# First edge layer of a graph network: segment sums merged over two tiles, and part of the adding moved into transposes on TensorE

## The diff under test

The second addition is done by DVE for the vector half alone; the first 128 columns of all four partial sums are transposed and added on PE. The dots with W2 no longer go through weights that were folded with the output weights ahead of time, but are multiplied with W2 itself (padded to 128 columns) and accumulated onto the transposes, in `fold`. In `messages` two of four matmuls go. Hits are searched for an even tile over its own and the next tile's 256 targets, so an edge of the even tile whose node occurs again in the odd one is summed there; `sums` of an odd tile has two matmuls. A scatter of an odd tile no longer waits for that of its even tile. `out` has eight buffers, `msg` four, `sum4` two.

```diff
 # scatter (POOL)
-                need(pool, scattered, 16 * n)
+                if k % 2 == 0:
+                    need(pool, scattered, 16 * n)
...
-                                        out[:, k % 4, :], None, compute_op=ALU.add).then_inc(scattered, 16)
+                                        out[:, k, :], None, compute_op=ALU.add).then_inc(scattered, 16)
 # copy_xd, copy_out (ACT)
-                need(act, msg_ready, n - 3)
+                need(act, tp_ready, n - 3)
...
-                need(act, scattered, 16 * (n - 3))
+                need(act, scattered, 16 * (n - 6 - k % 2))
...
 # add4, add2, find_hits (DVE)
-                need(dve, sum2_done, n)
+                need(dve, tp_ready, n - 1)
...
-                nc.vector.tensor_tensor(sum2[:, k % 2, :, :], sum4[:, 0:2, :], sum4[:, 2:4, :], ALU.add).then_inc(sum2_done, 1)
+                nc.vector.tensor_tensor(sum2[:, k % 2, :, :], sum4[:, k % 2, 0:2, P:], sum4[:, k % 2, 2:4, P:], ALU.add).then_inc(sum2_done, 1)
...
-                nc.vector.scalar_tensor_tensor(hits[:, k, :], target_row[:, c, t * P:(t + 1) * P], to_index[:, c, t:t + 1],
-                                               w["upper"][:, :], ALU.is_equal, ALU.mult, accum_out=seen[:, c, t:t + 1]).then_inc(hit_done, 1)
+                if t % 2 == 0:
+                    nc.vector.scalar_tensor_tensor(pair_hits[:, k // 2, :], target_row[:, c, t * P:(t + 2) * P], to_index[:, c, t:t + 1],
+                                                   w["upper"][:, :], ALU.is_equal, ALU.mult, accum_out=seen[:, c, t:t + 1]).then_inc(hit_done, 1)
+                else:
+                    nc.vector.scalar_tensor_tensor(own_hits[:, k // 2, :], target_row[:, c, t * P:(t + 1) * P], to_index[:, c, t:t + 1],
+                                                   w["upper"][:, 0:P], ALU.is_equal, ALU.mult, accum_out=seen[:, c, t:t + 1]).then_inc(hit_done, 1)
 # messages, sums, fold (PE)
-                nc.tensor.matmul(o, xd[:, k % 4, 2 * P:3 * P], w["l0_w2"][:, 0, :], start=True, stop=False)
-                nc.tensor.matmul(o, xd[:, k % 4, 3 * P:4 * P], w["l0_w2"][:, 1, :], start=False, stop=False)
-                nc.tensor.matmul(o, tpt[:, k % 2, 0:P], w["l0_out_a"][:, :], start=False, stop=False)
+                nc.tensor.matmul(o, tpt[:, k % 2, 0:P], w["l0_out_a"][:, :], start=True, stop=False)
...
-                nc.tensor.matmul(p_out[:, 0:D], hits[:, k, :], msg[:, k % 2, :], start=True, stop=True).then_inc(out_ready, 1)
+                if k % 2 == 0:
+                    nc.tensor.matmul(p_out[:, 0:D], pair_hits[:, k // 2, 0:P], msg[:, k % 4, :], start=True, stop=True).then_inc(out_ready, 1)
+                else:
+                    nc.tensor.matmul(p_out[:, 0:D], pair_hits[:, k // 2, P:], msg[:, (k - 1) % 4, :], start=True, stop=False)
+                    nc.tensor.matmul(p_out[:, 0:D], own_hits[:, k // 2, :], msg[:, k % 4, :], start=False, stop=True).then_inc(out_ready, 1)
...
+                for u in range(4):
+                    nc.tensor.matmul(p_tp[:, 0:P], sum4[:, k % 2, u, 0:P], w["ident"][:, :], start=(u == 0), stop=False, is_transpose=True)
                 for h in range(2):
-                    for u in range(2):
-                        last = nc.tensor.matmul(p_tp[:, h * P:(h + 1) * P], sum2[:, k % 2, u, h * P:(h + 1) * P], w["ident"][:, :],
-                                                start=(u == 0), stop=(u == 1), is_transpose=True)
+                    nc.tensor.matmul(p_tp[:, 0:P], w["l0_w2"][:, h * P:(h + 1) * P], xd[:, k % 4, (2 + h) * P:(3 + h) * P],
+                                     start=False, stop=(h == 1))
+                for u in range(2):
+                    last = nc.tensor.matmul(p_tp[:, P:2 * P], sum2[:, k % 2, u, :], w["ident"][:, :],
+                                            start=(u == 0), stop=(u == 1), is_transpose=True)
```

More of the change, by code:

```diff
@@ L75, in prepare @@
         ident4 = sem("w_ident4")
-        out_folded, mm2, l0_folded = sem("w_out_folded"), sem("w_product2"), sem("w_l0_folded")
+        l0_folded = sem("w_l0_folded")
         zeros_ready, zeroed = sem("zeros_ready"), sem("zeroed")
-        prod = ctx.enter_context(nc.psum_tensor("prod", [P, 5, 512], F32))
+        prod = ctx.enter_context(nc.psum_tensor("prod", [P, 3, 512], F32))
         block = ctx.enter_context(nc.Block(no_gpsimd_drain=True))
@@ L116, in _ @@
                 last = nc.vector.tensor_copy(w[name][:, :], prod[:, k, 0:D])
-            last.then_inc(out_folded, 1)
-            dve.wait_ge(mm2, 1)
-            nc.vector.tensor_copy(w["l0_w2"][:, :, :], prod[:, 3:5, 0:D]).then_inc(l0_folded, 1)
+            last.then_inc(l0_folded, 1)
         @block.tensor
@@ L128, in _ @@
             last.then_inc(mm, 1)
[L129 to L133, removed]
         @block.gpsimd
@@ L145, in _ @@
             pool.affine_select(out=w["upper"][:, :], in_=w["upper"][:, :], compare_op=ALU.is_ge, fill=0.0,
-                               base=0, pattern=[[1, P]], channel_multiplier=-1)
+                               base=0, pattern=[[1, 2 * P]], channel_multiplier=-1)
             pool.iota(w["spare4"][:, :], pattern=[[0, 2], [P, 2]], base=SPARE, channel_multiplier=1)
@@ L168, in edge_layer0 @@
         prod = sb("prod", [P, 2, EB, FW])
-        sum4 = sb("sum4", [P, 4, FW])
-        sum2 = sb("sum2", [P, 2, 2, FW])
+        sum4 = sb("sum4", [P, 2, 4, FW])
+        sum2 = sb("sum2", [P, 2, 2, P])
         tpt = sb("tpt", [P, 2, FW])
-        msg = sb("msg", [P, 2, D])
-        hits = sb("hits", [P, 8, P])
+        msg = sb("msg", [P, 4, D])
+        own_hits = sb("own_hits", [P, 4, P])
+        pair_hits = sb("pair_hits", [P, 4, 2 * P])
         seen = sb("seen", [P, 2, 4])
@@ L177, in edge_layer0 @@
         slot = sb("slot", [P, 2, 4], I32)
-        out = sb("out", [P, 4, D])
+        out = sb("out", [P, 8, D])
         tb = ctx.enter_context(nc.psum_tensor("a_tb", [P, 8, 2 * P], F32))
@@ L208, in turn @@
                     step(i, k)
-            turn(-1)
-            turn(0)
-            with eng.Fori(1, TURNS - 2) as i:
+            for i in range(-1, 2):
+                turn(i)
+            with eng.Fori(2, TURNS - 2) as i:
                 turn(i)
@@ L319, in copy_out @@
                 i, k, n = at
-                need(act, scattered, 16 * (n - 3))
+                need(act, scattered, 16 * (n - 6 - k % 2))
                 act.wait_ge(out_ready, n + 1)
-                nc.scalar.copy(out[:, k % 4, :], p_out[:, 0:D]).then_inc(out_copied, 1)
+                nc.scalar.copy(out[:, k, :], p_out[:, 0:D]).then_inc(out_copied, 1)
             def scale(at):
@@ L350, in copy_msg @@
                 i, k, n = at
-                need(dve, out_ready, n - 1)
+                need(dve, out_ready, n - 2)
                 dve.wait_ge(msg_ready, n + 1)
-                nc.vector.tensor_tensor(msg[:, k % 2, :], p_msg[:, 0:D], w["l0_bias"][:, :], ALU.add).then_inc(msg_copied, 1)
+                nc.vector.tensor_tensor(msg[:, k % 4, :], p_msg[:, 0:D], w["l0_bias"][:, :], ALU.add).then_inc(msg_copied, 1)
             def dot_products(at):
@@ L374, in add4 @@
                 i, k, n = at
-                need(dve, sum2_done, n)
+                need(dve, tp_ready, n - 1)
                 dve.wait_ge(vprod_done, n + 1)
                 dve.wait_ge(scaled, n + 1)
-                nc.vector.tensor_tensor(sum4[:, :, :], prod[:, k % 2, 0:4, :], prod[:, k % 2, 4:8, :], ALU.add).then_inc(sum4_done, 1)
+                nc.vector.tensor_tensor(sum4[:, k % 2, :, :], prod[:, k % 2, 0:4, :], prod[:, k % 2, 4:8, :], ALU.add).then_inc(sum4_done, 1)
             def add2(at):
@@ L404, in find_hits @@
                 c, t = k // 4, k % 4
-                need(dve, out_ready, n - 7)
+                need(dve, out_ready, n - 6)
                 if t == 0:
@@ L1342 @@
     ("l0_wt", (NS, P), (0, 4 * P), 1 / math.sqrt(2.0 * NV * EB)),
-    ("l0_w2_t", (0, NS), (0, EB * NV), 1 / math.sqrt(3.0 * 2.0 * NV * EB)),
+    ("l0_w2", (0, P), (0, 2 * P), 1 / math.sqrt(3.0 * 2.0 * NV * EB)),
 ]
@@ L1371, in build @@
         w["pass_semaphores"] = {name: ctx.enter_context(nc.semaphore("n_" + name)) for name in PASS_SEMAPHORES}
-        for name, shape, dt in (("ident", [P, P], F32), ("zeros", [P, 8 * (D + 2)], F32), ("upper", [P, P], F32), ("spare4", [P, 4], I32),
+        for name, shape, dt in (("ident", [P, P], F32), ("zeros", [P, 8 * (D + 2)], F32), ("upper", [P, 2 * P], F32), ("spare4", [P, 4], I32),
                                 ("mask", [P, 2, 2 * P], F32), ("spare", [P, 2], I32), ("eps", [P, 1], F32), ("ident4", [P, NV], F32),
                                 ("l0_out_a", [P, D], F32), ("l0_out_b", [P, D], F32),
-                                ("l0_bias", [P, D], F32), ("l0_w2", [P, 2, D], F32),
+                                ("l0_bias", [P, D], F32),
                                 ("seen", [P, 2 * PAIRS], F32), ("z_target", [P, 2 * PAIRS], F32), ("slots", [P, 2 * PAIRS], I32)):
@@ L1387, in build @@
```

(5 more changed lines are left out.)

## What the kernel has to compute

```python
xs, xv = x[col][:, :64], x[col][:, 64:].reshape(-1, 32, 3)
es, ev = e[:, :8], e[:, 8:].reshape(-1, 8, 3)
s1 = einsum('ea,eb,abc->ec', xs, es, W1) / sqrt(64 * 8)
s2 = einsum('eai,ebi,abc->ec', xv, ev, W2) / (sqrt(3) * sqrt(32 * 8))
v1 = einsum('ea,ebi,abc->eci', xs, ev, W3) / sqrt(64 * 8)
v2 = einsum('eai,eb,abc->eci', xv, es, W4) / sqrt(32 * 8)
tp = concatenate([(s1 + s2) / sqrt(2), ((v1 + v2) / sqrt(2)).reshape(E, -1)])
messages = tp @ Wm + bm
agg = segment_sum(messages, row, num_segments=50000)
x = layernorm(x + x + concatenate([x, agg]) @ Wu + bu)
```

## The kernel as it stood

| what | before |
|---|---|
| time, median of three runs | 7550.93 us |
| the profiled execution's own time, and its span | 7546.85 us, 7545.2 us |
| busy over the whole span | PE 6340.4 us (84%), DVE 5154.7 (68%), POOL 4634.5 (61%), ACT 3598.7 (48%) |
| stretch 800 to 1200 us, inside the first edge layer | PE 377.91 us, DVE 370.05, ACT 293.05, POOL 241.75 of 400; granted clock 1.00 |
| one second addition of DVE (128x512), 216 tiles of 600 to 1600 us | 692 ns |
| one search for hits of DVE (128x128), same stretch | 343 ns |
| one transposing pass of PE in `fold`, same stretch | 273 ns |

### Profiler output for the unedited kernel

One profiled execution on the slowest core, in us unless ns is written; L12 is line 12 of the kernel. 1 busy time (PEld: TensorE's weight loads), 2 busy tenths in 40 slices (PEclk: granted clock), 3 DMA queues, 4 the chain that ended last, 5 costly groups with the idle time before them and its releaser, 6 DMA issues. The chain is left out here.

```text
span 7545.2 us, 170049 instructions
## 1 busy us (share of the span) xinstructions
PE 6340.4 (84%) x41862; PEld 5322.0 (71%) x41862; DVE 5154.7 (68%) x18665; ACT 3598.7 (48%) x10102; POOL 4634.5 (61%) x3930
## 2 busy tenths in 40 slices
PE   8999999999979888888889888888889888888800
PEld 7788888888868766666678667666778667676700
DVE  4699999999978666666678544444478544444479
ACT  2577777777768422222268422222268322222255
POOL 2466656656522688888832588888832578888821
PEclk9999999999999899998999998999899998898855
DMA  7533333333367444444467544444467444444477
GB/s 259 143 70 73 71 71 71 71 72 71 73 193 256 116 73 72 72 74 72 72 186 254 129 74 74 75 75 73 76 198 256 117 74 74 75 74 75 74 247 272
DMA packets 693121, 866.71 MB, mean 115 GB/s; under 512 B 241146, under 2 KB 481502, under 8 KB 693046
## 3 DMA queue, kind: packets, MB, share of 16 engines
q0 software_dynamic: 363776, 514.66, 34.3%
q1 hardware_dynamic: 328982, 350.86, 16.0%
q10 hardware_dynamic: 288, 0.33, 0.0%
HBM read 446.67 MB, written 418.76 MB: 115 GB/s over the span
## 5 line engine op out<-in xcount | busy, mean ns | idle before, releaser
L770 PE MATMUL c_p_z<-s_c_same_b,s_c_mid 128*128 128x256 f32 x3528 | 1307.8, 458 | 347.7 <-DVE s_c_mid L734 344.2
L623 POOL DMA_INDIRECT base<-s_c_out,s_c_slot x784 | 1288.2, 1643 | 277.8 <-issue 236.3
L651 ACT COPY s_c_zt<-c_p_z 128x768 f32<-128x768 f32 x588 | 470.1, 799 | 2024.8 <-PE c_p_z L771 2024.8
L612 POOL DMA_INDIRECT s_c_rows<-table,s_c_from_index x1176 | 1184.4, 1007 | 373.8 <-issue 353.3
L289 POOL DMA_INDIRECT base<-a_out,a_slot x392 | 647.7, 1652 | 627.1 <-PE a_p_xd L471 459.3
L783 PE MATMUL c_p_out<-w_c_out,s_c_zt 128*128 128x160 f32 (+3 forms) x7056 | 1000.4, 294 | 2.3 <-ACT s_c_out L662 1.7
L770 PEld LDWEIGHTS c_p_z<-s_c_same_b,s_c_mid 128*128 128x128 f32 x3528 | 626.5, 222 | 516.2 <-DVE s_c_mid L734 471.7
L783 PEld LDWEIGHTS c_p_out<-w_c_out,s_c_zt 128*128 128x128 f32 x7056 | 963.0, 204 | 2.9 <-ACT s_c_out L662 2.0
L334 ACT ACTIVATE a_prod<-a_tb,a_attr 128x160 f32<-128x160 f32 x3136 | 938.9, 418 | 16.0 <-PE a_tb L456 15.7
L771 PEld LDWEIGHTS c_p_z<-s_c_same_a,s_c_mid 128*128 128x128 f32 x3528 | 793.4, 225 | 144.6
L1188 PE MATMUL n_p_o<-w_node_a,s_n_xta 128*128 128x256 f32 x2352 | 781.2, 414 | 43.7 <-ACT s_n_tout L1050 35.9
(11 more groups left out here) (146 smaller groups left out, 15388.5 us busy)
## 6 DMA issues: line engine op xcount, KB each, us to landing
s_n_src<-base SPq DMA_DIRECT2D x392, 320.0 KB, 3.2
base<-s_n_bout POOLq DMA_DIRECT2D x294, 320.0 KB, 2.5
table<-s_n_tout POOLq DMA_DIRECT2D x294, 320.0 KB, 3.3
s_c_target_row<-dst_row SPq DMA_DIRECT2D x294, 256.0 KB, 3.0
acc<-w_zeros SPq DMA_DIRECT2D x49, 648.0 KB
s_n_agg<-acc SPq DMA_DIRECT2D x98, 324.0 KB, 3.5
f_src<-x_segments SPq DMA_DIRECT2D x98, 320.0 KB, 4.0
base<-f_bout POOLq DMA_DIRECT2D x98, 320.0 KB, 3.9
```

The costliest lines, as they stand in the source:

```text
L612: pool.indirect_dma_start(rows[:, j, t, :], None, table, bass.IndirectOffsetOnAxis(ap=from_index[:, c, 2 * r + t:2 * r + t + 1], axis=0)). ...
L623: pool.indirect_dma_start(acc, bass.IndirectOffsetOnAxis(ap=slot[:, j % 4, t:t + 1], axis=0), out[:, j % 2, t, :], None, compute_op=ALU.ad ...
L651: nc.scalar.copy(zt[:, j % 2, :, :].rearrange("p k e -> p (k e)"), p_z[j % 2][:, 0:6 * P]).then_inc(z_copied, 1)
L770: nc.tensor.matmul(z, mid[:, s, 1, k, :], same_b[:, s, :], start=True, stop=False)
```

## Measured

Faster: a run takes 0.56% less time than it did.

The changed kernel takes 7509.31 us (median of 5 runs, 7507.52 to 7510.81), the kernel before, run beside it, 7551.61 us. The ratio is 0.9944, 95% interval 0.9929 to 0.9958: 42 us less. The profiled execution took 7509.31 us, with a span of 7507.6 us (before: 7545.2).

What follows compares the result with a forecast made beforehand. The prediction took PE, at 4.49 us a tile, as the bound after the scatters' 4.63: 0.14 us less 0.02 for waits, 0.12 x 392 = 47 us, giving about 7504 us, 8 times in 10 between 7472 and 7542 us.

Steps and rivals of the forecast that it cites:

- Step 1: First edge layer: chained scatters set the pace at 4.63 us a tile; the change removes POOL's 2.73 us wait once in two tiles.
- the step of 4.32 us: Timeline step before the change, 1105.16 to 1109.48, read as having hardly a wait on the scatter.
- Step 2: With the scatter off the path, PE bounds the tile: 4.23 us of its own work before the change, 4.49 us after.
- Step 3: PE's step grows 0.26 to 4.49 us; against 4.63 a tile gains 0.14 less 0.02 for waits, 47 us over 392.
- a loop of products and scaling: Loop in the edge layer's tile, taken to last 4.32 us, below the 4.49 us that PE needs after the change.
- Step 4: End of the first edge layer: the prediction had no term for a drain after the last tile.
- Step 5: Fold: two transposing passes +0.22 us, W2 matmuls +0.44 on PE; DVE loses about 0.33 of the second addition, not the bound.
- The way to the other side: PE's added passes stall, 0.2 us a tile more: step 4.71 us, kernel 7582 us; chance of slower 0.07.

## Looking back

### Why the prediction was right, and where it was not

**The cause of the 42 us.** Before, the pace and the end of the first edge layer were set by a chain on POOL's queue: scatter, two gathers, scatter, and the landing of the first scatter that the second waits for, 9.27 us for two tiles. The change lets the scatter of the odd tile go without the landing of the even one, which ended the chain's hold. Lengthening POOL's queue by one memset for two tiles made the kernel before 114 us slower and the changed one not at all (7506.9 against 7509.3 us). What then came was little in pace, since TensorE took over at 4.57 us a tile (busy 1000 of 1000 us in the profile), and as much again in the drain at the end: between the first and the last scaling 19.5 us were won, between the last scaling and the last scatter 17.8 us (29.0 to 11.2), 1.9 us in the preparation.

The missing wait is not the only thing that loosened the chain. With that one wait put back into the changed kernel it took 7536.4 us, and its trace lost the drain again (28.0 us) but only 3.2 of the 19.5 us of pace. The part of the additions that moved to TensorE (the fold) had shortened the chain too: alone, with every scatter still waiting, it brought two tiles from 9.27 to 9.03 us. So the missing wait is needed for the drain. For the pace it suffices, but most of the gain is there without it, as far as TensorE's 4.57 us lets it come.

**Step 1: the scatters set the pace before, at 4.63 us a tile, and the wait for the even tile's landing is what the change removes.** Right; with the sums merged over two tiles, that wait gone and the second addition left as it was, the kernel took 7486.4 us against 7556.5 beside it. One row was misread on the way: the step of 4.32 us was taken for one with hardly a wait on the scatter, but ACT's copy in it waited nearly as long as in the step before (0.95 us for 1.18):

```profile
1106.73 0.29 ACT L322 COPY a_out<-a_p_out 128x160 f32<-128x160 f32 x1 [0.95 <-DMA base<-a_out,a_slot]
```

**Step 2: then PE sets the pace.** Right: PE has no idle time in the changed kernel's record, and with two transposing passes taken from it and given back to DVE as the whole second addition the time fell to 7474.4 us.

**Step 3: PE's step is 4.49 us, the gain of pace 0.12 x 392 = 47 us.** This is the term that was mis-sized: 19.5 us measured. PE's step is 4.57 us. The added passes cost what their spacing before had said (0.11 us each), but the sum had also 0.11 us from the last transposing pass to the next products, and it is 0.20 us there: the last pass starts at 1110.12, the products at 1110.32, with 0.17 us of "issue" in front of their weight load in every tile. Of a gain of 0.14 us a tile, 0.08 lost is more than half. In most tiles before, this gap was hidden in the wait for the scaling, but in none of 215 was the distance shorter than 0.20 us, and in 60 it was just that. The step of 4.32 us that the prediction read is one of them: from the fold at 1108.95 to the products at 1109.48 are 0.53 us, where the sum had 0.44. So those 4.32 us were PE's own step, 4.23 + 0.09, and not a loop of products and scaling, as the prediction had it; that loop takes 4.20 us in the median of the changed kernel: from the start of the products to the end of the scaling, and 0.14 us to the next products, the shortest distance in the kernel before.

**Step 4, left out: the drain.** The prediction counted only steps in the steady state. The chain that set the pace had a queue in front of it (a result waited 14.7 us in the mean for its scatter, 1.2 us after the change), and this queue was worked off alone after the last tile, in 29 us. Its 17.8 us and the 1.9 us of preparation made up for some seven tenths of the 27.5 us that step 3 lacked. So the time forecast, 7504 us, lies close to 7509.3 in good part by luck: two errors of opposite sign.

**Step 5: the fold's half as cost on PE only.** The prediction priced the fold as +0.12 us on PE and its relief of DVE (0.33 us by its sum, 0.27 measured) as worth nothing. Behind the merging that is nearly so: with the merging alone a tile takes 4.50 us, with the fold on top of it 4.57, and the layer's last scatter starts 29 us later. It is less than 0.12 because TensorE had lost some 0.05 us a tile to waits for DVE without the fold. On the kernel before it is not so: the fold alone made it 53 us faster, as the trace shows a shorter first gather in the chain (1.08 for 1.33 us in the mean), which overlaps less with DVE's multiplication. The two halves are worth 70 and 53 us alone and 42 us together: each loosens the same chain, and the second then only adds work to the next bound.

**The way to the other side**, stalls where transposes and matmuls alternate in one accumulation, did not come: the four passes of W2 are 0.11 us apart between the transposes (1109.57 to 1110.01 for four).

### What to carry to other kernels

Ask of a pacing chain what queue stands in front of it: relieving it gives the steps and also the drain at the end. A bound that is only 0.1 us a step away has to be summed with its own issue gaps. Most steps hide them behind the present bound; the shortest steps of the trace show them, and where such a step is longer than the sum of its parts (4.32 for 4.23 us here), look for the rest between its rows first. And before two improvements are joined, time each alone: if both loosen the same chain, the one that loads the next engine (here the transposes on TensorE) may be worth less than nothing behind the other. To find out whether a half idle engine paces a loop, give it one more instruction.

### What the runs showed of the hardware

The issue of a gather on POOL waited for a DVE instruction that read two tiles in SBUF. In the kernel before, a first gather that started under one ended 0.88 to 0.90 us after DVE's end, whatever the overlap, so its record was 1.14 to 1.62 us long; clear of one, a gather took 0.97 us. In the changed kernel the same instruction lasts up to 1.82 us, and POOL has the slack for it. Where less than 0.09 us of DVE's multiplication was left when the gather started, as in a part of the gathers of the kernel with only the additions moved to TensorE, the gather took 1.02 us. When the two start almost together, the record of the changed kernel between 600 and 1600 us has a sharp border: the 13 first gathers recorded 0.020 to 0.030 us behind the start of DVE's multiplication were not held and took 1.02 us, with DVE's multiplication at 1.01 us instead of 0.95; those recorded 0.032 us behind it or more took up to 1.82 us. One of the 13:

```profile
1109.76 1.01 DVE L363 TENSOR_TENSOR a_dp<-a_rows,a_attr 128x768 f32<-128x768 f32 x1
1109.78 1.02 POOL L269 DMA_INDIRECT a_rows<-x,a_from_index  x1 [0.31 <-issue]
```

The Trainium skill, page "SBUF — State Buffer", section "Who interferes with whom", says that a DVE instruction with two SBUF inputs contends with a GpSimd instruction that reads SBUF, and that the order of issue decides which of the two blocks. The trace agrees as far as the gathers go, with a wait to DVE's end and 0.88 to 0.90 us after it, and the border of 0.03 us above fits the order of issue. The same section reports a probe in which `tensor_tensor` was not seen to stall a DMA; here the measurement differs, as such an instruction held up the issue of all 108 first gathers of the kernel before between 600 and 1600 us. That the gather's own read of its indices in SBUF is what waits is an inference; no run took that read away.

A scatter's landing held the next one back by 2.73 us in the median in the kernel before and 2.75 with only the additions moved to TensorE, from the end of its instruction to the start of the next. That part of the chain was constant; its other part was not.
